# Who copies the turned maxima into the query rows in the own attention: ScalarE in place of VectorE

## What was changed

`rows_by_scalar` decides who copies the turned parts. Where it is true, ScalarE does both copies (`rows_in`, L736), VectorE leaves the event out, and TensorE waits for the semaphore of ScalarE's copy before it uses the rows or the bank. So far it is true in the cross and the last attention; now in the own attention too. That concerns 8 turns of two copies each.

```diff
     def rows_by_scalar(self, e):
 
-        return e.what == "turn" and self.name != "own"
+        return e.what == "turn"
```

## The program it belongs to

```python
def mha(q, k, v):                       # H = 16 heads, d = 8
    scores = jnp.einsum('bqhd,bkhd->bhqk', qh, kh) / jnp.sqrt(jnp.asarray(d, q.dtype))
    attn = jax.nn.softmax(scores, axis=-1)
    out = jnp.einsum('bhqk,bkhd->bqhd', attn, vh)
    return out.reshape(B, Nq, C)
...
h = layer_norm(x) * (1.0 + scale_msa) + shift_msa
q, k, v = jnp.split(h @ qkv_w + qkv_b, 3, axis=-1)
x = x + (mha(q, k, v) @ self_o_w + self_o_b) * gate_msa        # own
q = layer_norm(x, norm2_g, norm2_b) @ q_w + q_b
k, v = jnp.split(context @ kv_w + kv_b, 2, axis=-1)
x = x + mha(q, k, v) @ cross_o_w + cross_o_b                   # cross
x = x + mlp(layer_norm(x)) * gate_mlp
...                                                            # then the second block: last, over the context again
return x_q + (out @ Wp + bp)
```

## Where the time went without the edit

| | |
|---|---|
| median of the runs | 447.87 us |
| profiled execution | 449.76 us, span of its slowest core 447.4 us |
| TensorE matmul busy | 400.2 us (89%) |
| VectorE busy | 337.8 us (75%) |
| ScalarE busy | 310.2 us (69%) |
| GpSimd busy | 123.9 us (28%) |
| chain that ended last | TensorE 52%, VectorE 27%, ScalarE 6%, GpSimd 2% |

### Its profile

The page is one execution under the profiler, slowest core; times in us unless marked ns, Lnnn a source line. Parts: engine busy times, 40 slices in busy tenths (PEclk is TensorE's granted clock), DMA queues, the critical chain, the costliest instruction groups (busy, mean ns, idle before and its releaser), DMA issues.

```text
span 447.4 us, 11398 instructions; the slowest of 8 cores (441.9 to 447.4 us)
## 1 busy us (share of the span) xinstructions
PE 400.2 (89%) x4597; PEld 195.9 (44%) x4597; DVE 337.8 (75%) x808; ACT 310.2 (69%) x418; POOL 123.9 (28%) x171
## 2 busy tenths in 40 slices
PE   4897988779899999999999989787999999999985
PEld 4673333354334444444444435642344444444432
DVE  4666786549898999889898801397999999999801
ACT  1673464653557888887888897632578888888894
POOL 4127363742222544555544340000000000000000
PEclk8898598999999999999999999997899999999999
DMA  7769999953106475948011117996043754500000
GB/s 191 282 154 176 198 254 215 239 128 96 56 24 94 80 132 98 152 114 133 27 50 37 37 37 110 129 129 94 1 74 41 111 90 59 77 1 1 3 1 7
DMA packets 16892, 44.03 MB, mean 98 GB/s; under 512 B 3860, under 2 KB 10136, under 8 KB 15048
## 3 DMA queue, kind: packets, MB, share of 16 engines
q1 hardware_dynamic: 15432, 38.39, 44.9%
q0 software_dynamic: 1408, 4.92, 4.2%
HBM read 32.61 MB, written 10.69 MB: 97 GB/s over the span
## 4 chain that ended last, share of the span: by engine, by line
PE 52%; DVE 27%; ACT 6%; issue 3%; POOL 2%; DVEq 0%; ACTq 0%; POOLq 0%
DVE max_part L943 22%; PE ps L1298 18%; PE ps L1254 12%; PE ps L1271 9%; PE ps L1125 5%; ACT probs L724 4%; PE ps L1110 1%; PE ps L1151 1%; PE ps L1163 1%; DVE stats L847 1%; PE ps L1305 1%; POOL rstd L552 1%; PE ps L1221 1%; POOL xh L567 0%; PE ps L1135 0%
## 5 line engine op out<-in xcount | busy, mean ns | idle before, releaser
L943 DVE TENSOR_REDUCE max_part<-ps 128x1 f32<-128x512 f32 (+2 forms) x422 | 271.6, 695 | 32.0 <-PE ps L1254 30.3
L724 ACT ACTIVATE probs<-ps 128x1024 f32<-128x1024 f32 (+1 forms) x224 | 223.5, 1009 | 56.2 <-PE ps L1271 51.6
L1298 PE MATMUL ps<-probs,cross_values 128*17 128x256 f32 x816 | 65.1, 385 | 3.6 <-ACT probs L724 3.0
L1298 PE MATMUL ps<-probs,last_values 128*17 128x256 f32 x816 | 65.8, 389 | 2.4 <-ACT probs L724 1.7
L1271 PE MATMUL ps<-cross_queries,keys 51*128 51x128 bf16 x816 | 59.0, 218 | 0.5 <-ACT cross_queries L736 0.5
L1271 PE MATMUL ps<-last_queries,keys 51*128 51x128 bf16 x816 | 53.8, 220 | 0.6 <-ACT last_queries L736 0.6
L1254 PE MATMUL ps<-keys,cross_queries 51*128 51x512 bf16 (+1 forms) x156 | 50.8, 374 | 3.5 <-DVE max_part L943 1.3
L1254 PE MATMUL ps<-keys,last_queries 51*128 51x512 bf16 (+1 forms) x156 | 51.0, 376 | 0.0
L552 POOL TENSOR_TENSOR rstd<-mv,minus_half 128x4 f32<-128x4 f32 (+2 forms) x19 | 17.4, 917 | 93.6 <-DVE mv L860 93.6
L1271 PEld LDWEIGHTS ps<-cross_queries,keys 51*128 51x128 bf16 x816 | 37.9, 94 | 9.9 <-issue 6.9
L1271 PEld LDWEIGHTS ps<-last_queries,keys 51*128 51x128 bf16 x816 | 36.3, 95 | 13.3 <-issue 9.0
(11 more groups left out here) (147 smaller groups left out, 439.3 us busy)
## 6 DMA issues: line engine op xcount, KB each, us to landing
keys<-last_k_parts SPq DMA_DIRECT2D x48, 200.1 KB, 8.8
keys<-cross_k_parts SPq DMA_DIRECT2D x24, 200.1 KB, 7.1
cross_k_parts<-kp POOLq DMA_DIRECT2D x12, 384.0 KB, 9.9
last_k_parts<-kp SPq DMA_DIRECT2D x12, 384.0 KB, 2.9
nat<-in_ctx SPq DMA_DIRECT2D x12, 256.0 KB, 4.3
keys<-cross_k_parts SPq DMA_DIRECT2D x24, 128.0 KB, 9.3
keys<-cross_k_parts SPq DMA_DIRECT2D x24, 72.1 KB, 2.4
keys<-own_k_parts SPq DMA_DIRECT2D x48, 32.0 KB, 5.6
```

Of the source, the lines that this page charges most:

```text
L724: nc.scalar.activation(probs[:, g % 2, :, 0:n, :].rearrange("p s t q -> p s (t q)"), src, ACT.Exp, scale=SCALE).then_inc(sem(f"{at.name}_e ...
L943: nc.vector.tensor_reduce(max_part[:, p % 2, half, k:k + 1], src.rearrange("p b n -> p (b n)"), AX_X, ALU.max).then_inc(sem(f"{at.name}_ma ...
L1298: last = nc.tensor.matmul(ps[32 * n:32 * n + VW, O_BANK, 0:2 * P], values[at.name][:, t, p, :], probs[:, g % 2, :, n, :], start=(t < TILES ...
```

## Expected

No single engine was taken to bound the own attention, but a chain through TensorE, ScalarE and VectorE. Delays of 1.2, 1.0, 0.5 and 0.4 us less a 1.0 us gain made about 2 us: 449.6 us, range 446.9 to 452.2.

## On the chip

Slower: a run takes 1.1% more time than it did.

The changed kernel takes 453.12 us (median of four runs, 452.49 to 453.58) against 447.78 us before: the ratio is 1.0109, with a 95% interval of 1.0080 to 1.0137, or 5.3 us slower. The forecast was 449.6 us with a range of 446.9 to 452.2. In some runs the cores of one die ran at a clearly lower clock; they count in the medians, but ratios, intervals and the means over cores leave them out.

What follows compares the result with a forecast made beforehand.

Steps and rivals of the forecast that it cites:

- The order: Own attention: ScalarE's copy, queued ahead of the key reads, idles until the turn; keys and next exponential start 1.0-1.2 us late.
- first two such turns: Own attention, turns ending at 50.67 and 56.88 us: key reads start 1.2 and 1.0 us late.
- the sum: Whole kernel: 1.2 + 1.0 + 0.5 + 0.4 - 1.0, about 2 us slower, less a little taken up by slack.
- VectorE's relief: Own attention: VectorE loses 8 pairs of copies, 3.4 us of work; two or three on the chain, gain near 1 us.
- the delays: Own attention: late key reads and exponentials in four batches, put at 1.2, 1.0, 0.5 and 0.4 us.
- the batch that had been counted half: Own attention, third batch, at 61 us: same lateness, but VectorE holds the chain, so half counted, 0.5 us.
- the one near 72 us: Own attention, fourth batch, near 72 us: estimated to cost 0.4 us.
- the one near 78 us: Own attention, batch at 78 us: said to have slack, so no delay was counted.
- The length of the copies: Own attention, ScalarE: 16 added copies of 0.268 us, 0.54 us a turn; their place matters more than this.

## Afterwards

### Why the prediction was wrong

The direction and the main mechanism were right, the size was not: about 2 us were forecast, 5.3 us were measured (453.12 us against 447.78), outside the range that ended at 452.2 us.

**The order was the right mechanism.** The forecast said that ScalarE, whose queue has the copy ahead of the key reads, would idle until the turn, which TensorE does after the keys, and so start the key reads and the next exponential 1.0 to 1.2 us late. In the profile after, ScalarE stood 1.52 and 2.88 us at the first two such turns and TensorE then stood 1.59 and 1.51 us before its value sums. The kernel before with that wait alone added, and no copy, was 0.83% slower; with two copies of the same size added and no wait it took the same time (ratio 0.9981, interval 0.9939 to 1.0023). The Trainium skill, "PSUM — Partial Sum Buffer", section "Engine vs sequencer instructions", calls ScalarE's queue strictly first in, first out; the trace agrees, the key read starts 0.02 us behind the copies (48.21 to 48.23 us) though its data were ready before.

**The step that failed is the sum: it had no term for TensorE's clock.** It took every duration as in the rows and added the waits. But after the change TensorE stands 1.0 to 1.6 us in four of the eight pairs (core 7), and its time at the lower of its two clock levels (half speed) in the own attention rose from 13.4 to 20.0 us in the mean of the cores; on the slowest core of the profile after the clock was 0.50 to 0.54 from 57 to 72 us, and eight matmuls took 1.02 us in place of 0.63. With idle matmuls, whose result nobody uses, put into four of those stands, and ScalarE still waiting for each turn, the half-speed time was 3.1 us, the stretch from the first turn to the normalised token 48.9 us instead of 54.9, and the time level with the kernel before (ratio 1.0005, interval 0.9967 to 1.0044). The Trainium skill, "TensorE: Matmul & The Clock Gate", section "A second HAM failure mode: psum-queue depth-cycling", tells of a kernel in which short idle times between groups of matmuls made the clock go up and down; the filled stands agree with it, as their half-speed time fell from 20.0 to 3.1 us.

**So the main cause of the 5.3 us is the order in ScalarE's queue, and it acts twice.** On cores whose clock never fell in that stretch, both kernels filled, it took 48.7 us with the change and 46.05 us without: 2.6 us by the delay itself. Without idle matmuls the change cost 5.4 us there (54.9 against 49.5 us), so 2.8 us more came with the clock. By the mean core span the parts are 2.6 and 1.4 us of 4.0 us, as what follows the stretch took 0.8 us less after the change; the 5.3 us are of the slowest core, and the three cores with the most half-speed time (27.3 to 30.8 us) were the longest.

**That about 2 us were forecast and 2.6 us measured at full clock is in part luck**, as two terms were off in opposite directions. VectorE's relief from its copies had been counted as a gain of 1 us and was worth nothing: its maxima waited 12.8 us for TensorE after the change and 4.8 us before (means of the cores), and at full clock the kernel with ScalarE's copies behind the key reads took 46.1 us for the stretch, the kernel before 46.05 us (both with the same idle matmuls). And the delays, 3.1 us in the forecast's sum, came to 2.6 us at full clock.

**The batches were not sized as they came out.** In the batch that had been counted half, at 0.5 us, TensorE stood 1.03 us (core 7). In the one near 72 us, put at 0.4 us, it did not stand for the exponential at all. In the one near 78 us, said to have slack, it stood 1.60 us. The waits for the exponential grew by 5.0 us in all, from 1.4 to 6.4 us in the mean of the cores.

**The length of the copies was read rightly**, 0.268 us each, and it counts only behind the wait. At full clock the wait alone cost 0.7 us of the stretch (46.7 us on one core, against 46.05) and the wait with the copies 2.6 us; the copies without the wait cost 0.1 us of mean core span.

What stays open is when the clock falls. TensorE's waits do not decide it alone: with ScalarE's wait alone added, one core stood 4.2 us in five waits and kept the full clock, while another with the same waits had 13.7 us at half speed; and the kernel before, with 1.4 us of such waits, had 13.4 us of half-speed time. The idle matmuls both shorten the stands and give TensorE more work, and which of the two keeps the clock up was not tried, nor which of the four filled stands matters most. The split between delay and clock rests on one profiled execution of each kernel, and the kernels ran on different chips.

### What to carry to other kernels

Before a small operation is given to an engine with spare time, compare the order of the two queues, not the loads: an operation that waits for something late must not stand ahead of work whose input is already there. Putting it behind that work made the copies free. And where a change makes TensorE stand for a microsecond again and again, reckon with matmuls at half speed as well; idle matmuls in the stands show quickly, by experiment, how much of a loss is clock. Where single cores kept the full clock, compare those: here two kernels with ScalarE's copies in the same place agreed within 0.1 us of the stretch (46.0 and 46.1 us), while the medians of the kernel before on two chips lay 2.3 us apart (450.24 and 447.94 us).

### What the runs showed of the hardware

One program on eight cores had very different clocks in one execution: with the copies behind the key reads, two cores ran the own attention with no half-speed time at all and had spans of 440.2 and 440.6 us (mean clock 0.988), while another had 24.0 us of it and a span of 450.6 us (0.956). As the slowest core is what counts, the time can move by more than the mean core does: with the copies behind the key reads the mean span was 2.0 us above before and the slowest core 3.0 us (450.4 against 447.4 us).

At full clock the stretch from the first turn to the normalised token repeated closely: 46.03 to 46.07 us on six cores of the kernel before with idle matmuls.

In the kernel before, idle matmuls took 1.4 us off the mean core span, yet the time did not change by its interval (0.9968 to 1.0018).
